# Two of four token tiles of each closing group weighed and summed on TensorE, and the last tile's activations signalled singly

## What was changed

TensorE weighs and sums token tiles 2 and 3 of each group. ScalarE and VectorE multiply the identity matrix by the per-token weights (eight 128x128 diagonal matrices each); TensorE multiplies each diagonal matrix with the expert rows, and the two products of a tile sum in PSUM. VectorE takes tiles 0 and 1 as before, and then multiplies TensorE's two tiles, read from PSUM, by the gate. Thirty bf16 matmuls of 512 columns, whose results nobody reads, are issued ahead of the sums. In the last of the 39 tiles ScalarE signals each of its four activations, and TensorE waits for them one by one.

```diff
+        scales = pr[:, 0, :, :]...rearrange("p (g n k) c -> p g n k c", g=4, n=2)
+        summed = [each[:, 0:2 * P] for each in (sc[:, 2, :], mx[:, 0, :], mx[:, 1, :], mx[:, 2, :])]
...
@@ ScalarE, silu_tile
-                ins.then_inc(s["hid_ready"], 1)
+                    if i == ROUTED - 1 or f == NF - 1:
+                        ins.then_inc(s["hid_ready"], 1)
@@ ScalarE, last stage
+            act.wait_ge(s["acc_done"], 4)
+            for g in range(4):
+                for n in range(2):
+                    ins = act.activation(scales[:, g, n, 0, :], ident[:, :], ACT.Copy,
+                                         scale=tw[:, 4 * g + 2 + n, 0:1])
+                ins.then_inc(s["scale0_ready"], 1)
             for g in range(4):
                 act.wait_ge(yk_in[g], 16)
-                for n in range(4 * g, 4 * g + 4):
+                for n in range(4 * g, 4 * g + 2):
                     act.activation(yk[:, n, 0, :], yk[:, n, 0, :], ACT.Copy,
                                    scale=tw[:, n, 0:1]).then_inc(s["y0_ready"], 1)
@@ VectorE, last stage
             for g in range(4):
+                for n in range(2):
+                    ins = dve.tensor_scalar(scales[:, g, n, 1, :], ident[:, :], tw[:, 4 * g + 2 + n, 1:2], None, ALU.mult)
+                ins.then_inc(s["scale1_ready"], 1)
+            for g in range(4):
-                for n in range(4 * g, 4 * g + 4):
-                    dve.wait_ge(s["y0_ready"], n + 1)
-                    ins = dve.scalar_tensor_tensor(...)
+                for n in range(2):
+                    dve.wait_ge(s["y0_ready"], 2 * g + n + 1)
+                    ins = dve.scalar_tensor_tensor(...)
                 chained(ins)
-                chained(dve.tensor_tensor(yk[:, tiles, 0, :], yk[:, tiles, 0, :], gate, ALU.mult))
+                dve.tensor_tensor(yk[:, 4 * g:4 * g + 2, 0, :], yk[:, 4 * g:4 * g + 2, 0, :], gate[:, 0:2, :], ALU.mult)
+                dve.wait_ge(s["sum_ready"], g + 1)
+                chained(dve.tensor_tensor(yk[:, 4 * g + 2:4 * g + 4, 0, :], summed[g].rearrange("p (n c) -> p n c", n=2),
+                                          gate[:, 2:4, :], ALU.mult))
                 dve.tensor_tensor(yout[:, tiles, :], yk[:, tiles, 0, :], acc[:, tiles, :], ALU.add).then_inc(s["y_ready"], 1)
@@ TensorE, down_tile
                 for f in range(NF):
+                    if i == ROUTED - 1 and f:
+                        pe.wait_ge(s["hid_ready"], i + 1 + f)
@@ TensorE, after the last tile
+            def weighted_sums(g):
+                pe.wait_ge(s["scale0_ready"], g + 1)
+                pe.wait_ge(s["scale1_ready"], g + 1)
+                pe.wait_ge(yk_in[g], 16)
+                for n in range(2):
+                    for k in range(2):
+                        first = n == 0 and k == 0
+                        ins = pe.matmul(summed[g][:, P * n:P * n + P], scales[:, g, n, k, :], yk[:, 4 * g + 2 + n, k, :],
+                                        start=first, stop=True, skip_group_check=not first)
+                ins.then_inc(s["sum_ready"], 1)
+
+            pe.wait_ge(s["acc_done"], 4)
+            for _ in range(30):
+                pe.matmul(sc[:, 0, :], identb[:, :], after[:, :, :].rearrange("p h n -> p (h n)"), start=True, stop=True)
+            for g in range(4):
+                weighted_sums(g)
```

More of the change, by code:

```diff
@@ L338, in adaln_layer @@
         hid = pr[:, 4, 0:2, :]
+        scales = pr[:, 0, :, :].rearrange("p h (m c) -> p (h m) c", c=P).rearrange("p (g n k) c -> p g n k c", g=4, n=2)
+        summed = [each[:, 0:2 * P] for each in (sc[:, 2, :], mx[:, 0, :], mx[:, 1, :], mx[:, 2, :])]
         h2T = hT
@@ L397, in adaln_layer @@
             xn2_ready gx_ready up_ready dn_ready acc_done y_ready wog_ready
-            act_free rowm_ready gs_ready""".split()
+            act_free rowm_ready gs_ready scale0_ready scale1_ready sum_ready""".split()
         s = {n: sem(n) for n in names}
@@ L1490, in _ @@
             for g in range(4):
+                for n in range(2):
+                    ins = dve.tensor_scalar(scales[:, g, n, 1, :], ident[:, :], tw[:, 4 * g + 2 + n, 1:2], None, ALU.mult)
+                ins.then_inc(s["scale1_ready"], 1)
+            for g in range(4):
                 tiles = slice(4 * g, 4 * g + 4)
                 gate = gB[:, 1, g // 2:g // 2 + 1, :].broadcast_to([P, 4, C])
-                for n in range(4 * g, 4 * g + 4):
-                    dve.wait_ge(s["y0_ready"], n + 1)
-                    ins = dve.scalar_tensor_tensor(out=yk[:, n, 0, :], in0=yk[:, n, 1, :], scalar=tw[:, n, 1:2],
-                                                   in1=yk[:, n, 0, :], op0=ALU.mult, op1=ALU.add)
+                for n in range(2):
+                    dve.wait_ge(s["y0_ready"], 2 * g + n + 1)
+                    ins = dve.scalar_tensor_tensor(out=yk[:, 4 * g + n, 0, :], in0=yk[:, 4 * g + n, 1, :],
+                                                   scalar=tw[:, 4 * g + n, 1:2], in1=yk[:, 4 * g + n, 0, :],
+                                                   op0=ALU.mult, op1=ALU.add)
                 chained(ins)
-                chained(dve.tensor_tensor(yk[:, tiles, 0, :], yk[:, tiles, 0, :], gate, ALU.mult))
+                dve.tensor_tensor(yk[:, 4 * g:4 * g + 2, 0, :], yk[:, 4 * g:4 * g + 2, 0, :], gate[:, 0:2, :], ALU.mult)
+                dve.wait_ge(s["sum_ready"], g + 1)
+                chained(dve.tensor_tensor(yk[:, 4 * g + 2:4 * g + 4, 0, :], summed[g].rearrange("p (n c) -> p n c", n=2),
+                                          gate[:, 2:4, :], ALU.mult))
                 dve.tensor_tensor(yout[:, tiles, :], yk[:, tiles, 0, :], acc[:, tiles, :], ALU.add).then_inc(s["y_ready"], 1)
```

## The program it belongs to

```python
logits = relu(xf @ Wr1 + br1) @ Wr2 + br2
gates = softmax(logits)
tg, ti = top_k(gates, 2)
tg = softmax(tg / 2)
out = silu(xf @ Ws1 + bs1) @ Ws2 + bs2                    # shared expert
for e in range(8):
    h = silu(xf @ We1[e] + be1[e]) @ We2[e] + be2[e]
    out = out + sum(tg * (ti == e))[:, None] * h
x = x + gb * out
```

## Where the time went without the edit

| | before |
|---|---|
| time, median of 3 runs | 447.58 us (446.93 to 448.43) |
| span of the profiled execution | 445.2 us |
| TensorE busy | 397.4 us, 89% of the span |
| VectorE busy | 326.0 us, 73% |
| ScalarE busy | 265.9 us, 60% |
| GpSimd busy | 142.9 us, 32% |

### Its profile

How to read it: one execution, slowest core, us unless ns; L and a number is a source line. 1 busy time by engine, 2 the same in 40 slices (tenths; PEclk the granted TensorE clock), 3 DMA queues, 4 the chain that set the end, 5 groups by cost and what they waited for, 6 DMA issues and landing times.

```text
span 445.2 us, 9323 instructions
## 1 busy us (share of the span) xinstructions
PE 397.4 (89%) x2901; PEld 231.8 (52%) x2901; DVE 326.0 (73%) x1187; ACT 265.9 (60%) x609; POOL 142.9 (32%) x237
## 2 busy tenths in 40 slices
PE   6679889989999999999989899999989999999900
PEld 3335433443443543545533443434767889999900
DVE  5747799888888887889796887735687665555527
ACT  3623647647666766667665566787756755555632
POOL 2520350000010020105576333504177575334410
PEclk9959999999999999999999999999999999999975
DMA  5433321044040120210210000493012233210153
GB/s 151 144 112 109 94 58 54 1 104 148 1 110 1 35 77 0 67 45 0 68 45 18 21 21 18 116 315 70 7 54 67 73 91 95 68 36 27 37 194 102
DMA packets 28819, 31.77 MB, mean 71 GB/s; under 512 B 4851, under 2 KB 23387, under 8 KB 28267
## 3 DMA queue, kind: packets, MB, share of 16 engines
q1 hardware_dynamic: 26067, 26.12, 21.1%
q0 software_dynamic: 2272, 4.67, 3.1%
q10 hardware_dynamic: 432, 0.39, 0.3%
HBM read 21.04 MB, written 9.85 MB: 69 GB/s over the span
## 4 chain that ended last, share of the span: by engine, by line
PE 69%; DVE 14%; issue 5%; DMA 5%; ACT 3%; POOL 2%; SPq 1%; DVEq 0%; ACTq 0%; POOLq 0%
PE oacc L1665 14%; PE mx L1612 12%; PE sc L1643 11%; PE sc L1798 6%; PE oacc L1811 6%; DVE mxp L1235 3%; DVE masked L1231 3%; PE sc L1648 2%; PE sc L1818 2%; PE mx L1765 2%; PE mx L1674 2%; ACT osb L903 2%; POOL slot_rows L734 2%; PE mx L1754 1%; DMA parts<-token_results 1%
## 5 line engine op out<-in xcount | busy, mean ns | idle before, releaser
L894 ACT ACTIVATE pr<-sc 128x512 f32<-128x512 f32 (+1 forms) x296 | 154.0, 579 | 87.3 <-PE sc L1648 47.6
L1612 PE MATMUL mx<-S 72*128 72x512 bf16 (+3 forms) x384 | 112.8, 331 | 13.6 <-DMA S<-q_parts 6.1
L1231 DVE CUSTOM_DVE_ANT_0 masked<-mx,later 128x128 f32<-128x128 f32 (+3 forms) x256 | 111.6, 485 | 17.0 <-PE mx L1612 16.1
L1643 PE MATMUL sc<-S 75*128 75x512 bf16 (+3 forms) x373 | 108.1, 328 | 0.0
L1235 DVE TENSOR_REDUCE mxp<-mx 128x1 f32<-128x512 f32 x128 | 82.5, 684 | 20.9 <-PE mx L1612 20.5
L1665 PE MATMUL oacc<-pr,vb 128*32 128x512 f32 (+3 forms) x768 | 73.9, 493 | 0.0
L1612 PEld LDWEIGHTS mx<-S 72*128 72x128 bf16 x384 | 34.7, 99 | 52.2 <-DVE mxp L1231 14.8
L958 ACT ACTIVATE pr<-sc,bcur 128x128 f32<-128x128 f32 x156 | 44.6, 369 | 26.6 <-PE sc L1798 26.5
L1643 PEld LDWEIGHTS sc<-S 75*128 75x128 bf16 x373 | 34.5, 97 | 46.4 <-issue 21.2
L740 POOL DMA_INDIRECT token_results<-S,xrow x39 | 39.1, 1003 | 48.0 <-DVE S L1372 44.6
L654 POOL CAST neg<-negm 128x16 bf16<-128x16 f32 x16 | 3.2, 198 | 139.7 <-DVE negm L1244 139.7
(11 more groups left out here) (279 smaller groups left out, 471.2 us busy)
## 6 DMA issues: line engine op xcount, KB each, us to landing
S<-q_parts SPq DMA_DIRECT2D x48, 96.0 KB
S<-k_parts SPq DMA_DIRECT2D x21, 192.0 KB
xrow<-slot_rows SPq DMA_DIRECT2D x39, 64.5 KB, 1.8
S<-in_we SPq DMA_DIRECT2D x1, 2048.0 KB, 9.1
S<-in_we SPq DMA_DIRECT2D x4, 512.0 KB, 9.9
parts<-token_results SPq DMA_DIRECT2D x4, 512.0 KB, 5.7
x_sb<-in_x SPq DMA_DIRECT2D x4, 256.0 KB, 4.0
out_y<-attn SPq DMA_DIRECT2D x4, 256.0 KB, 2.3
```

The lines of the kernel that those rows point to most:

```text
L894: act.activation(pr[:, group % NBUF, h:h + n, at:at + w], src, ACT.Exp, scale=float(DK) ** -0.5).then_inc(s["exp_done"], 1)
L1231: ins = dve.tensor_tensor_reduce(masked[:, d % 2, w * m:w * m + w], unit[a][:, w * m:w * m + w], later[:, HALF - w:HALF], 1.0, LOWEST, ALU ...
L1612: ins = pe.matmul(dst[:, w * m:w * m + w], S3[0:CROSS, r3, 1, q:q + P], S3[0:CROSS, r3, 0, kk:kk + w], start=(m == 0), stop=True, skip_gro ...
L1643: ins = pe.matmul(dst[:, w * m:w * m + w], S3[0:CROSS + 3, r3, 0, kk:kk + P], S3[0:CROSS + 3, r3, 1, q:q + w], start=(m == 0), stop=True, ...
```

## Timing with the edit

New time over old: 0.9944, so faster.

| | before | after |
|---|---|---|
| time, median of 11 runs each | 448.59 us | 446.71 us |
| lowest and highest | 446.93 to 452.70 | 444.98 to 448.49 |
| ratio | | 0.9944 (95% interval 0.9921 to 0.9968) |
| span of the profiled execution | 445.2 us | 443.5 us |
| TensorE busy | 397.4 us | 408.2 us |

The medians differ by 1.9 us. The ratio is taken from all the runs and not from the two medians: by it the change makes the kernel faster by 0.56%, that is 2.5 us of 448.59 (interval 1.4 to 3.5 us), and the means of the 11 runs, 448.98 and 446.45 us, differ by as much. Runs that lie over 1.5% above the fastest of the same kernel are left out of every ratio.

The account below looks back on a forecast made before the run. The prediction took the end as one serial chain, with VectorE working without pause through four groups; 1.4 us from the groups plus 0.3 from the last tile, 1.7 us, gave 445.9 us, range 444.7 to 447.4.

Parts of the forecast that it names:

- The end is one serial chain with VectorE at its last part, without a pause.: Kernel's end: last scatter lands (2.26 us), token results read back (4.41), then VectorE works through four groups of 2.50 us each.
- VectorE's share of a group falls by 0.35 us to 2.15.: Closing stage: two sums (about 0.56 us), gate in halves, same addition; 2.50 to about 2.15 us a group, 1.4 over four.
- the gate in two halves: VectorE's gate product in each closing group: a half of 256 columns should take about 0.43 us, against 0.69 whole.
- The extra for PSUM: Gate product in the closing groups: a half read from PSUM takes a little more than about 0.43 us.
- The diagonal matrices cost nothing.: Before the closing groups: the scales are built in the wait between 425.5 and 431.5 us and cost nothing.
- The first sum comes just before VectorE wants it, at full clock, thanks to the fillers.: First closing group: TensorE's eight records take 1.06 us, sum there about 432.8, VectorE asks at 433.0; fillers last to about 430.
- The last tile's addition comes 0.8 us sooner, and 0.3 of it comes through.: Last tile: three products move under the activations, addition 0.8 us sooner; GpSimd's scatters allow at most 0.54, 0.3 taken.
- the bound of 0.54 us: Last tile: GpSimd's previous scatter ends at 423.86, the last began at 424.40, so at most 0.54 us comes through.
- The slower end, fillers at half clock.: Before the first sum: fillers take 12.8 us, not 6.4, sum held until 437, about 450 us total; slower given 0.08.
- the 3.5 us that the prediction read from one trace: TensorE's clock before the change: full until after 427, some 3.5 us behind the last matmul, at half from 429 on.

## Looking back

### Why the prediction was right

It forecast a gain of 1.7 us on the 447.58 us that three runs of the kernel before had given, so 445.9 us. Measured are 1.9 us between the medians of 11 runs and 2.5 us (1.4 to 3.5) by the ratio of all the runs, and 446.71 us lies in its range. The time is 0.8 us above the forecast although the gain was no smaller, because the median of the kernel before rose by 1.0 us with more runs, to 448.59. **The main cause is that VectorE, which alone sets the pace of the closing stage, does two weighted sums a group and not four, while TensorE does the other two: the stage took 8.73 us instead of 10.61, which is 1.88 us.** With the single signals of the last tile taken out again the stage still took 8.74 us and the ratio was 0.9943 (0.9922 to 0.9964), so the gain does not come from the last tile.

- *The end is one serial chain with VectorE at its last part, without a pause.* Right. The chain after the change is the same, with groups of 2.04 us.
- *VectorE's share of a group falls by 0.35 us to 2.15.* The direction is right and the size too small: it fell by 0.46. The two sums brought 0.52 on the chain (1.06 to 0.54), near the 0.57 assumed. The mis-sized term is the gate in two halves: the prediction took 0.43 for each and more from PSUM. The first cost 0.42, but the second only 0.34, because the kernel does not wait for the first half and the second begins under its end. With a wait put between them the second half began 0.46 us behind the first instead of 0.34, and a group took 2.17 us, close to the 2.15 forecast. The extra for PSUM is not there: 417 ns from PSUM, 418 ns from SBUF in a kernel with the sums left on VectorE. That kernel's stage was 0.28 us longer than before, so the halves by themselves lose a little, and the gain is that of the two sums.
- *The diagonal matrices cost nothing.* Right: the eight matrices of each engine are done at 428.83, the results arrive at 431.6.
- *The first sum comes just before VectorE wants it, at full clock, thanks to the fillers.* Right: the eight records took 1.13 us (forecast 1.06), and the margin is 0.2 us (432.86 against 433.07). With the fillers removed the granted clock was 0.50 from 431 to 435, VectorE waited 0.66 us for the first sum, the stage took 9.47 us and the ratio was 0.9960 (0.9942 to 0.9979). By the traces the fillers bring 0.74 us of the 1.88.
- *The last tile's addition comes 0.8 us sooner, and 0.3 of it comes through.* Right in kind, the sizes less so: the addition came 0.6 us sooner, and GpSimd's previous scatter and a gap of 0.30 us behind it, which the bound of 0.54 us had left out, held the last scatter, so that 0.24 us came through. The 0.3 was picked below its bound and not worked out, so its nearness to 0.24 is luck. Put into the kernel before alone, the single signals gave a ratio of 0.9987 (0.9967 to 1.0008).
- *The slower end, fillers at half clock.* It did not happen: 30 fillers took 6.64 us, at a granted clock of 1.00.

The sum by the traces is 1.88 + 0.24 = 2.1 us, against 1.4 + 0.3 in the forecast. It lies between the 1.9 us of the medians and the 2.5 of the ratio, and well inside the interval; what is left over has no cause that the traces show. They do show how much the part ahead of the change, which is the same in all, differs from one execution to the next: the last tile's up products began between 420.2 and 423.3 us in six of the kernels, and at 427.3 in the seventh, whose clock had been lower from 50 to 100 us.

On the wait between the halves a section of the Trainium skill and the measurement differ. The Trainium skill, "VectorE: DVE Perf Modes", section "The DRAIN you can't avoid", says that leaving semaphores out between chained VectorE operations saves nothing, with eight copies equally long either way, though it adds that an operation that is not held starts earlier. Here the wait between two products that do not depend on each other cost 0.12 us a group, 0.49 us in all. The measurement decides for this case. The Trainium skill, "VectorE: DVE Perf Modes", in its section on the trn2 errata, gives (N + 151) / 0.96 ns for an f32 tensor_tensor and calls it exact at 512 and 2048 columns. For 256 columns that is an estimated 424 ns, and the trace has 425 for the first half.

### What to carry to other kernels

When one engine alone sets the pace of a closing stage, work handed to an idle engine is worth what leaves the chain, provided that its first result is on time: 0.66 us of waiting for the first sum would have eaten a third of this gain. Without the fillers TensorE was idle for 8 us before its first sum, and it paid to keep it busy through that wait. Two operations on VectorE that do not depend on each other should stand side by side without a wait, which was worth 0.12 us a pair here; and before work is brought forward, look at what follows it: a scatter in progress, and the 0.30 us behind it, let only 0.24 of 0.6 us through.

### What the runs showed of the hardware that was not expected

- The start of the second of two independent 128x256 f32 products on VectorE: 0.34 us behind the first without a wait, 0.46 us with one, at a duration of 0.42 us either way (417 ns without the wait, 424 ns with it).
- The operand of such a product in PSUM rather than SBUF: 417 against 418 ns.
- GpSimd began a ready indirect scatter 0.30 us after the end of the one before, with the fillers on TensorE (the whole change) and without them (the single signals alone in the kernel before); the scatter itself took 0.96 us.
- TensorE's granted clock was still full for some microseconds of idleness, and not equally long: with its last matmul at 423.68 us it was 0.63 in the mean of 427 to 429 in the kernel before, and with the last matmul at 424.2 us it was 1.00 in that stretch and 0.60 in 429 to 431 in the change without fillers. With the gate's product in two halves in the kernel before, the last matmul ended at 426.77 us and the clock was 0.99 in 427 to 429 and 0.50 in 429 to 431. So the 3.5 us that the prediction read from one trace do not carry over to the others.
